# A third buffer set for weight quantization, and a query weight reduced in each half

## The edit

Three buffer sets instead of two for the prepass, with the back part of a slice (second multiply and store) recorded two slices behind its front part instead of one. The weight reduction moves into the query projection's loop: it is done in each of the two halves, block by block, with the matmuls of a block behind it, and the reduced blocks live in two small buffers each instead of 16. The four bursts of 12 slices in the weight reduction are gone; those slices are taken up by the bursts behind the attention chunks.

```diff
+        PPAR = 3
-        UB = [psb(f"UB{i}", [128, W], I32) for i in range(2)]
+        UB = [psb(f"UB{i}", [128, W], I32) for i in range(PPAR)]
...
         def _prepass_front(i):
-            p = i % 2
+            p = i % PPAR
...
         def _prepass_back(i):
-            p = i % 2
+            p = i % PPAR
...
                 _prepass_front(i)
-                if i >= 1:
+                if i >= 2:
+                    _prepass_back(i - 2)
+                if i == NSL - 1:
                     _prepass_back(i - 1)
-                if i == NSL - 1:
                     _prepass_back(i)
...
             WQS = [tsb("WQS0", [128, D], F32)] * 2
-            WQH = tsb("WQH", [128, DC * 512], BF16)
-            WQL = tsb("WQL", [128, DC * 512], BF16)
+            WQH = [tsb(f"WQH{i}", [128, 512], BF16) for i in range(2)]
+            WQL = [tsb(f"WQL{i}", [128, 512], BF16) for i in range(2)]
...
-            for d in range(DC if UPTO >= 3 else 0):
-                ...
-                P.op("DV", wred, reads=[("WQS", 0)], writes=[("WQHL", d), "WRED"])
-                if d % 4 == 3:
-                    emit_prepass(12)
...
                 emit_prepass(24)
-                def qmm(e):
-                    for d in range(DC):
-                        ...
-                P.op("PE", qmm,
-                     reads=[("WQHL", d) for d in range(DC)]
-                           + [("XS", d) for d in range(DC)],
-                     writes=[("PQ", oc) for oc in range(OC)])
+                for d in range(DC):
+                    par = d % 2
+                    P.op("SY", lambda e, d=d, p=par: e.dma_start(
+                        out=WQS[p][:], in_=wqt[d * 128:(d + 1) * 128, :]),
+                        writes=[("WQS", 0)], is_dma=True, stream="WQS0")
+
+                    def wred(e, d=d, p=par):
+                        for gg in range(4):
+                            dst = WRED[:, gg * 128:(gg + 1) * 128]
+                            sl = lambda h: WQS[0][:, (gg + 4 * h) * 128:(gg + 4 * h + 1) * 128]
+                            e.tensor_tensor(dst, sl(0), sl(1), ADD)
+                            e.drain()
+                            e.tensor_tensor(dst, dst, sl(2), ADD)
+                            e.drain()
+                            e.tensor_tensor(dst, dst, sl(3), ADD)
+                            e.drain()
+                        e.tensor_copy(WQH[p][:], WRED[:])
+                        e.drain()
+                        return e.tensor_tensor(WQL[p][:], WRED[:], WQH[p][:], SUB)
+                    P.op("DV", wred, reads=[("WQS", 0)], writes=[("WQHL", par), "WRED"])
+
+                    def qmm_d(e, d=d, p=par, first=(d == 0), last=(d == DC - 1)):
+                        ...
+                        for oc in range(OC):
+                            ...
+                            e.matmul(PQ[oc][:], wh, rh, start=first, stop=False)
+                            e.matmul(PQ[oc][:], wl, rh, start=False, stop=False)
+                            instr = e.matmul(PQ[oc][:], wh, rl, start=False, stop=last)
+                        return instr
+                    P.op("PE", qmm_d, reads=[("WQHL", par), ("XS", d)],
+                         writes=[("PQ", oc) for oc in range(OC)])
```

More of the change, by code:

```diff
@@ L284, in build_program @@
         QL = asb("QL", [128, OC * NTOK], BF16)
+        PPAR = 3
         psb = lambda n, s, d: a_es.enter_context(nc.sbuf_tensor(n, s, d))
-        UB = [psb(f"UB{i}", [128, W], I32) for i in range(2)]
[L287 to L292, removed]
+        UB = [psb(f"UB{i}", [128, W], I32) for i in range(PPAR)]
+        SCB = [psb(f"SCB{i}", [128, W], I32) for i in range(PPAR)]
+        SCIB = [psb(f"SCIB{i}", [128, W], I32) for i in range(PPAR)]
+        YB = [psb(f"YB{i}", [128, W], F32) for i in range(PPAR)]
+        IIB = [psb(f"IIB{i}", [128, W], I32) for i in range(PPAR)]
+        Q1B = [psb(f"Q1B{i}", [128, W], F32) for i in range(PPAR)]
+        WQB = [psb(f"WQB{i}", [128, W], BF16) for i in range(PPAR)]
         _pp = [0]
@@ L473, in build_program @@
             PQ = [tps(f"PQ{i}", [128, HNT]) for i in range(4)]
-            NTTH = NHALF // 128
-            for d in range(DC if UPTO >= 3 else 0):
[L477 to L495, removed]
-                P.op("DV", wred, reads=[("WQS", 0)], writes=[("WQHL", d), "WRED"])
-                if d % 4 == 3:
-                    emit_prepass(12)
             for half in range(2 if UPTO >= 3 else 0):
@@ L515, in build_program @@
                 emit_prepass(24)
-                def qmm(e):
-                    for d in range(DC):
-                        first, last = d == 0, d == DC - 1
+                for d in range(DC):
[18 more added lines that the diff above has]
+                    def qmm_d(e, d=d, p=par, first=(d == 0), last=(d == DC - 1)):
+                        rh = XSH[:, d * NHALF: d * NHALF + HNT]
+                        rl = XSL[:, d * NHALF: d * NHALF + HNT]
                         for oc in range(OC):
[L521 to L524, removed]
+                            wh = WQH[p][:, oc * 128:(oc + 1) * 128]
+                            wl = WQL[p][:, oc * 128:(oc + 1) * 128]
                             e.matmul(PQ[oc][:], wh, rh, start=first, stop=False)
@@ L527, in qmm @@
                             instr = e.matmul(PQ[oc][:], wh, rl, start=False, stop=last)
-                    return instr
-                P.op("PE", qmm,
-                     reads=[("WQHL", d) for d in range(DC)]
-                           + [("XS", d) for d in range(DC)],
-                     writes=[("PQ", oc) for oc in range(OC)])
+                        return instr
+                    P.op("PE", qmm_d, reads=[("WQHL", par), ("XS", d)],
+                         writes=[("PQ", oc) for oc in range(OC)])
                 for oc in range(OC):
```

## The computation

```python
def attn(x, WQ, bQ, WK, bK, WV, bV, proj):        # x: 4 x 2048 x 2048
    Q = x @ WQ.T + bQ                             # 2048 columns
    K = x @ WK.T + bK                             # 512 columns, tiled 4 times
    V = x @ WV.T + bV                             # 512 columns, tiled 4 times
    scores = einsum('btd,bsd->bts', Q, K)         # over all 2048 columns
    scores = where(causal, -inf, scores)
    attn = softmax(scores) / sqrt(128.0)
    return einsum('bts,bsd->btd', attn, V) @ proj

def ffn(x, gate_w, up_w, down_w, gs, us, ds):     # weights 2048 x 6144
    q = lambda w: w.astype(float8_e4m3fn).astype(float32)
    fuse = silu((x @ q(gate_w)) * gs) * ((x @ q(up_w)) * us)
    return (fuse @ q(down_w)) * ds

x = layernorm(x + attn(x, ...))
x = layernorm(x + ffn(x, ...))
```

## Where the time went without the edit

| what | value |
|---|---|
| time, median of 2 runs | 6352.89 us (6285.53 and 6420.26) |
| profiled execution, its own time | 6286.62 us |
| span in the profile, slowest core | 6285.0 us (others from 6262.9) |
| TensorE / VectorE / ScalarE / GpSimd busy | 2885.8 / 2196.4 / 858.0 / 1446.8 us |
| K and V stage | about 0 to 1490 us |
| weight reduction with its bursts | about 1490 to 1868 us |
| query projection, two halves with a burst each | about 1868 to 2040 us |
| attention with its bursts, and the output projection's start | about 2040 to 3640 us |

### One profiled run, no edit

How to read it: one execution, slowest core, us unless ns; L and a number is a source line. 1 busy time by engine, 2 the same in 40 slices (tenths; PEclk the granted TensorE clock), 3 DMA queues, 4 the chain that set the end, 5 groups by cost and what they waited for, 6 DMA issues and landing times.

```text
span 6285.0 us, 50295 instructions; the slowest of 8 cores (6262.9 to 6285.0 us)
## 1 busy us (share of the span) xinstructions
PE 2885.8 (46%) x13154; PEld 1303.9 (21%) x13154; DVE 2196.4 (35%) x4149; ACT 858.0 (14%) x1350; POOL 1446.8 (23%) x1174
## 2 busy tenths in 40 slices
PE   2302222140002300110220337699999989999993
PEld 0101111010001100000110212344444434444440
DVE  3333433333433323332332333433333333333333
ACT  1122121111112222222222101000000000000001
POOL 2343233323233455445335200000000000000000
PEclk9656666575556655555555558899999999999996
DMA  3233322332233222222112040222222222222211
GB/s 96 81 99 89 95 88 88 100 87 86 100 102 97 77 90 81 73 73 90 63 63 90 31 161 0 80 63 78 72 65 79 68 61 75 76 62 78 74 41 54
DMA packets 371087, 491.13 MB, mean 78 GB/s; under 512 B 41969, under 2 KB 247921, under 8 KB 366706
## 3 DMA queue, kind: packets, MB, share of 16 engines
q1 hardware_dynamic: 285554, 404.00, 21.5%
q10 hardware_dynamic: 82944, 75.53, 3.5%
q0 software_dynamic: 2304, 8.39, 0.4%
HBM read 403.87 MB, written 83.89 MB: 78 GB/s over the span
## 4 chain that ended last, share of the span: by engine, by line
PE 44%; DVE 20%; issue 15%; POOL 12%; DMA 4%; DVEq 3%; ACT 1%; POOLq 1%; SPq 0%; ACTq 0%
POOL WQB L323 11%; PE PD L941 6%; PE PD L943 5%; PE PG L909 5%; PE PG L911 5%; PE PU L911 5%; PE PU L909 5%; DVE SCB L306 4%; DVE SCIB L308 4%; DVE SCB L304 4%; DMA XF<-x_seq_t 1%; DMA WQS<-wqt 1%; DMA PRJ<-proj 1%; PE PK L405 1%; PE PV L440 1%
## 5 line engine op out<-in xcount | busy, mean ns | idle before, releaser
L310 POOL TENSOR_TENSOR YB<-UB,SCIB 128x512 f32<-128x512 f32 x576 | 726.6, 1261 | 2136.6 <-DVE SCIB L308 2136.6
L304 DVE TENSOR_SCALAR SCB<-UB 128x512 int32<-128x512 int32 x576 | 245.7, 427 | 1619.9 <-POOL WQB L323 1617.0
L323 POOL TENSOR_TENSOR WQB<-Q1B,SCB 128x512 bf16<-128x512 f32 x576 | 735.3, 1276 | 1.0 <-ACT Q1B L317 1.0
L315 ACT ACTIVATE IIB<-YB 128x512 int32<-128x512 f32 x576 | 362.6, 630 | 2492.4 <-POOL YB L310 2492.4
L941 PE MATMUL PD<-FH,QD 128*128 128x512 bf16 x1536 | 599.2, 390 | 104.4 <-DVE FL L933 104.0
L964 POOL DMA_DIRECT2D y_t<-SX x16 | 8.6, 543 | 2681.8 <-DVEq L842 2681.8
L909 PE MATMUL PG<-XSH,QG 128*128 128x512 bf16 x1536 | 584.6, 381 | 86.8 <-DVE XSL L874 86.8
L943 PE MATMUL PD<-FL,QD 128*128 128x512 bf16 x1536 | 599.0, 390 | 0.0
L911 PE MATMUL PG<-XSL,QG 128*128 128x512 bf16 x1536 | 584.6, 381 | 0.0
L909 PE MATMUL PU<-XSH,QU 128*128 128x512 bf16 x1536 | 582.1, 379 | 0.0
L911 PE MATMUL PU<-XSL,QU 128*128 128x512 bf16 x1536 | 582.1, 379 | 0.0
(11 more groups left out here) (130 smaller groups left out, 3618.0 us busy)
## 6 DMA issues: line engine op xcount, KB each, us to landing
UB<-gate_i SPq DMA_DIRECT2D x192, 256.0 KB, 2.8
UB<-up_i SPq DMA_DIRECT2D x192, 256.0 KB, 2.8
UB<-down_i SPq DMA_DIRECT2D x192, 256.0 KB, 2.6
QG<-sc_g SPq DMA_DIRECT2D x512, 96.0 KB, 2.0
QU<-sc_u SPq DMA_DIRECT2D x512, 96.0 KB, 2.0
QD<-sc_d SPq DMA_DIRECT2D x96, 512.0 KB, 3.5
sc_g<-WQB ACTq DMA_DIRECT2D x192, 128.0 KB, 2.1
sc_u<-WQB ACTq DMA_DIRECT2D x192, 128.0 KB, 2.1
```

Source lines behind the costliest of these rows:

```text
L304: e.tensor_single_scalar(SCB[p][:], UB[p][:], EXPBITS, AluOpType.bitwise_and)
L310: P.op("GP", lambda e, p=p: e.tensor_tensor(YB[p][:], UB[p][:].bitcast(F32), SCIB[p][:].bitcast(F32), MUL), reads=[("U", p), ("SCI", p)], ...
L315: e.activation(IIB[p][:], YB[p][:], AF.Copy, bias=C0, scale=8.0)
L323: P.op("GP", lambda e, p=p: e.tensor_tensor(WQB[p][:], Q1B[p][:], SCB[p][:].bitcast(F32), MUL), reads=[("Q1", p), ("SC", p)], writes=[("WQ ...
```

## Timing with the edit

The kernel now needs 2.9% more time.

The change made the kernel slower: the ratio of the time after to the time before is 1.0293, with a 95% interval of 1.0277 to 1.0308. The kernel took 6462.8 to 6469.4 us after and 6278.7 to 6286.3 us before. These are the executions with all cores at the usual TensorE clock; in 8 of the 12 after, and in all of two experiments, some cores had a lower one and took longer (the median of all 12 is 6662.69 us), so of those two experiments only the cores at the higher clock are read. The forecast was 6470 us.

The account below looks back on a forecast made before the run. Where the change acts, VectorE's instruction order was taken to bound the kernel. The 6286 us before, plus 170 us for the weight reduction and 14 us for the last blocks' matmuls, gave 6470 us, range 6430 to 6550 us.

Parts of the forecast that it names:

- second pass of the query weight reduction: Weight reduction: all 16 blocks run in each half, 334 us against 165 us before, adding 170 us in VectorE's order.
- Half of each pass: Weight reduction: a block's period of 10.77 us is 5.17 us waiting for its load and 5.6 us on VectorE.
- the turns of VectorE and GpSimd: Quantization slices in bursts: the third buffer set does not open the closed loop; the period stays 4.36 us.
- The strongest rival: Bursts: VectorE runs a slice ahead, GpSimd's 1.8 us wait goes from 576 slices, near 5430 us; faster by over 2%: 0.04.
- 48 slices: Slices leaving the weight and query stage return behind the attention chunks at the same price, 4.36 us apart: zero net.
- the last block's matmuls in each half: End of each half of the query projection: only these projection matmuls show, about 7 us per half, 14 us in the sum.
- The matmuls between the other blocks: Query projection: 12 matmuls at 0.63 us behind each block stay under 8 us, hidden within the block's period.

## Afterwards

### Why the prediction was right

The main cause is the second pass of the query weight reduction, which runs behind a single load buffer. It was forecast at 170 us (334 us of reduction against 165) and measured 171 us (336 against 165), out of 182 us by which the span grew. With both passes and the third buffer set taken back, the cores at the same clock as in the changed kernel (0.726) still took 6463 to 6476 us, against 6445 to 6467 us in the changed kernel. With the blocks then reduced only once and all else left, the kernel took 6304 to 6311 us. So the pass is the loss and the third set is not.

Half of each pass was a wait, as the forecast said: one block took 5.6 us of VectorE's time and 5.2 us of waiting, because the next load of 1 MB (4.9 us) could start only when the only buffer had been read. With a second load buffer the waiting fell from 157 to 0.5 us and the time to 6304 to 6314 us, although every block was still reduced twice. That is more than the waiting that the change had added, since 75 of the 157 us were there before it; the other half of the second pass, 90 us of work, stayed. The Trainium skill (Trainium Kernel Development and Optimization, section Best Practices) advises double buffers so that loads run under the work. These runs agree, with 165 us of span for the second load buffer, and add that a third set in another place brought some 15 us at most.

The forecast held that three buffer sets leave the turns of VectorE and GpSimd as they were, because the second multiply of a slice was also recorded one slice later. The trace agrees: slices come 4.36 us apart after as before, VectorE waiting 2.92 us in each. With three sets and the multiply recorded one slice behind, as before the change, slices came 3.16 to 3.40 us apart and four cores at a clock of 0.733 to 0.739 took 5898 to 5926 us. The strongest rival, a time near 5430 us if the third set let VectorE run ahead, was thus right in its kind and wrong for this order of recording. Its size was too large as well: it took all of GpSimd's 1.8 us wait to go, but 0.5 us stayed, the multiplies themselves grew from 1.26 and 1.27 us to as much as 1.46, and VectorE's second and third steps grew from 0.43 us to about 1.3, so that a slice gained 0.96 us on average.

The forecast that 48 slices cost the same behind the attention chunks as in the weight reduction held closely: attention grew by 209.6 us, and 48 x 4.36 = 209.

The term that was mis-sized is the last block's matmuls in each half, forecast at 14 us for both. VectorE does wait at that place, 6.31 and 6.18 us, but it had waited 3.99 and 4.04 us there before the change too, so only 4.5 us are new. The forecast multiplied the 0.63 us of one matmul by 12, which gives 7.6 us. But the matmuls overlap: at this length one starts every 0.43 us, and one such group of 12 ran from 1646.57 to 1651.27 us, 4.7 us in all. The matmuls between the other blocks cost nothing, as forecast. That the sum came within 2 us of the profiled execution (6468.54 us) is therefore partly luck: this term was some 9 us too large, and some 6 us of the growth came from elsewhere.

### What to carry to other kernels

A buffer set more helps only if the instruction that frees it moves ahead in its engine's list: follow one slice around the loop of waits before counting on it, and look at both engines' releasers. When memory is freed by computing something twice, the price is the whole period of that work in the order of the engine that does it, waits for loads included; look there first for a load that can be fetched ahead. Work that was moved here from one serial stretch to another with the same limit kept its price, 4.36 us a slice.

### What the runs showed of the hardware

In this kernel VectorE's steps and GpSimd's multiplies get in each other's way. In the kernel after, where they take turns, a step takes 0.43 us; with the loop opened, a step that starts under a running multiply takes 1.34 us, and most of the second multiplies grow from 1.27 to about 1.45 us. The Trainium skill (SBUF — State Buffer, section Who interferes with whom) says that VectorE in a two-port mode and GpSimd share a port pair, and that the one that comes second stands still for the other's whole instruction. The trace agrees for these two steps: the one of 1.34 us that starts at 2199.55 us ends at 2200.89 us, 0.28 us after the multiply that ran from 2199.35 to 2200.61 us, and the next one ends at 2202.31 us, 0.28 us after the multiply that ended at 2202.03 us. The trace does not show in which mode the steps ran. In this kernel the two steps grew by 991 us in all, against the 1,600 us of VectorE's waiting that opening the loop removed.

Matmuls in small groups ran slower almost without costing time. The profile page's groups for the first projection matmul (busy us, mean ns, then idle time before it with its releaser), first before and then after:

```profile
L525 PE MATMUL PQ<-XSH,WQH 128*128 128x512 bf16 x128 | 51.0, 398 | 589.2 <-DMA UB<-up_i 487.1
```

```profile
L522 PE MATMUL PQ<-XSH,WQH 128*128 128x512 bf16 x128 | 75.9, 593 | 565.2 <-DVE WQL L513 565.2
```

Twelve at a time, behind some 6 us of idle, most of them took 0.63 us; the granted clock was 0.50 of full speed, the lower of its two levels (1.2 GHz), in such a group from 1636 to 1640 us. Before, all 192 of a half ran in one go: the first ones took 0.63 us, and most took 0.38 us, with a granted clock of 1.00 (2.4 GHz) from 1905 to 1920 us. TensorE's busy time grew by 71 us in the whole kernel, and all but the last group of each half is hidden, since TensorE waits for VectorE in this stage.
